# A decoder layer with latent attention: queue order, causal mask of the maxima, and order on GpSimd

## The edit

In six parts:

- SyncE issues the operand copies of group n+2 ahead of the copy of the maxima of group n+1.
- The causal mask of the maxima is no longer accumulated by a matmul of TensorE; VectorE adds a mask tile and takes the maximum in one `tensor_tensor_reduce` per head (16 instructions a group in place of 11). The sign is turned when ScalarE copies the row.
- GpSimd divides and splits group n-1 ahead of all three `add_keys` of group n; VectorE's four reciprocals are moved ahead accordingly (after fills 1, 2, 3, 4 in place of 2, 4, 6, 8).
- The sums of the rotation are written in place (`rot`), without the second buffer `rEO`.
- The values of batch 0 are projected after the first maxima, and the first key tile before kpe.
- TensorE adds the later sums ahead of the last piece of the output projection.

```diff
-INVERT_AT = (2, 4, 6, 8)
+LOWEST = -3.0e38
+INVERT_AT = (1, 2, 3, 4)
...
             def operands(k):
                 sp.wait_ge(s_rope, 2 * k + 2)
-                spread(QT[0:HALF, :, :], rEO[:, 0, :], k)
-                spread(QT[HALF:ROPE, :, :], rEO[:, 1, :], k)
+                spread(QT[0:HALF, :, :], rot[:, 0, :], k)
+                spread(QT[HALF:ROPE, :, :], rot[:, 1, :], k)
...
             for n in range(GROUPS):
-                if n + 1 < GROUPS:
-                    maxima(n + 1)
                 if n + 2 < GROUPS:
                     sp.wait_ge(s_st, NF * (n + 1))
                     operands(n + 2)
+                if n + 1 < GROUPS:
+                    maxima(n + 1)
...
+            g.memset(masked.ap(), 0.0).then_inc(s_cst, 1)
...
+            g.affine_select(out=masked[:, SEQ - P:], in_=masked[:, SEQ - P:], compare_op=ALU.is_ge, fill=MASKED, base=0,
+                            pattern=[[-1, P]], channel_multiplier=1).then_inc(s_cst, 1)
...
             def rope_sums(k):
                 pool.wait_ge(s_tv, pj.count["O", k])
-                if k > 0:
-                    pool.wait_ge(s_qk[(k - 1) % 2], QK_DONE * ((k + 1) // 2))
-                g.tensor_tensor(out=rEO[:, 0, :], in0=rot[:, 0, :], in1=rot[:, 2, :], op=ALU.subtract).then_inc(s_rope, 1)
-                g.tensor_tensor(out=rEO[:, 1, :], in0=rot[:, 1, :], in1=rot[:, 3, :], op=ALU.add).then_inc(s_rope, 1)
+                g.tensor_tensor(out=rot[:, 0, :], in0=rot[:, 0, :], in1=rot[:, 2, :], op=ALU.subtract).then_inc(s_rope, 1)
+                g.tensor_tensor(out=rot[:, 1, :], in0=rot[:, 1, :], in1=rot[:, 3, :], op=ALU.add).then_inc(s_rope, 1)
...
-                add_keys(n, 1)
                 if n > 0:
                     divide(n - 1)
-                add_keys(n, 2)
-                if n > 0:
                     split(n - 1)
-                add_keys(n, 3)
+                for j in range(1, TB):
+                    add_keys(n, j)
...
             def rope_E(k):
                 ps = tile("E", k)
                 if k > 0:
-                    dve.wait_ge(s_rope, 2 * k)
+                    dve.wait_ge(s_qk[(k - 1) % 2], QK_DONE * ((k + 1) // 2))
...
-                v.tensor_reduce(out=negmax[:, block_, heads[0]:heads[0] + n],
-                                in_=MX[i % 2][:, 0:n * w].rearrange("p (h k) -> p h k", h=n), axis=AX.X, op=ALU.max,
-                                negate=True).then_inc(s_nm, 1)
+                for x, h in enumerate(heads):
+                    part = MX[i % 2][:, x * w:(x + 1) * w]
+                    last = v.tensor_tensor_reduce(out=part, in0=part, in1=masked[:, SEQ - w:], scale=1.0, scalar=LOWEST,
+                                                  op0=ALU.add, op1=ALU.max, accum_out=negmax[:, block_, h:h + 1])
+                last.then_inc(s_nm, 1)
...
-                a.copy(negs[:, :], ps[0:GROUP, :]).then_inc(s_ts, 1)
+                a.activation(negs[:, :], ps[0:GROUP, :], ACT.Copy, scale=-1.0).then_inc(s_ts, 1)
...
-                    te.matmul(ps[:, x * w:(x + 1) * w], QT[0:QK, slot, block_ * P:w].bitcast(F32R),
-                              KT[0:QK, slot, 0:w].bitcast(F32R), start=(x == 0), stop=False)
-                te.matmul(ps[:, 0:n * w].rearrange("p (h k) -> p h k", h=n)[:, :, block_ * P:w], identb[:, :],
-                          maskb[:, :].unsqueeze(1).to_broadcast([P, n, P]), start=False, stop=True).then_inc(s_mx, 1)
+                    last = te.matmul(ps[:, x * w:(x + 1) * w], QT[0:QK, slot, block_ * P:w].bitcast(F32R),
+                                     KT[0:QK, slot, 0:w].bitcast(F32R), start=True, stop=True)
+                last.then_inc(s_mx, 1)
...
                 if out:
                     output(w, 2)
+                later_sums(n)
+                if out:
                     output(w, 3)
-                later_sums(n)
```

More of the change, by code:

```diff
@@ L66, in __init__ @@
         self.order = [("xT", 0, c) for c in range(DC)]
-        self.order += [("qa", 0), ("E", 0), ("O", 0), ("N", 0), ("ckv", 0), ("kpe", 0), ("K", 0)]
-        self.order += [("V", 0, t) for t in range(TB)] + [(kind, 1) for kind in "EONK"] + [("NEG", 0)]
+        self.order += [("qa", 0), ("E", 0), ("O", 0), ("N", 0), ("ckv", 0), ("K", 0), ("kpe", 0)]
+        self.order += [(kind, 1) for kind in "EONK"] + [("NEG", 0)] + [("V", 0, t) for t in range(TB)]
         for n in range(GROUPS):
@@ L149, in attention_block @@
         rot = sb("rot", [P, 4, SEQ])
-        rEO = sb("rEO", [P, 2, SEQ])
         nst = sb("nst", [P, SEQ])
@@ L159, in attention_block @@
         negmax = sb("negmax", [P, TB, GROUP])
+        masked = sb("masked", [P, SEQ])
         negs = sb("negs", [GROUP, SEQ])
@@ L258, in _ @@
             g.memset(ones32.ap(), 1.0).then_inc(s_cst, 1)
-            pool.wait_ge(s_cst, 5)
+            g.memset(masked.ap(), 0.0).then_inc(s_cst, 1)
+            pool.wait_ge(s_cst, 6)
             g.affine_select(out=identb.ap(), in_=identb.ap(), compare_op=ALU.not_equal, fill=1.0, base=0,
@@ L499, in _ @@
             rope_kpe(0)
-            copy_odd("V", 0, V)
             rope_E(1)
@@ L503, in _ @@
             ln1_stats(1)
+            dve.wait_ge(s_cst, 9)
             for f in range(NF):
                 neg_max(0, f)
+            copy_odd("V", 0, V)
             do = Chain(dve, s_chain)
@@ L640, in _ @@
             keys(0)
-            copy_tile(V[:, 0, :], "V", 0, 0)
-            copy_tile(V[:, 2, :], "V", 0, 2)
             queries(1)
@@ L645, in _ @@
             maxima(0)
+            copy_tile(V[:, 0, :], "V", 0, 0)
+            copy_tile(V[:, 2, :], "V", 0, 2)
             act.wait_ge(s_pad, 2)
@@ L820, in output @@
                 te.matmul(ps[:, :], low, wo_high[:, c, :], start=False, stop=True).then_inc(s_pj, 1)
-            pe.wait_ge(s_cst, 7)
+            pe.wait_ge(s_cst, 8)
             xT_tiles(0)
@@ L829, in _ @@
             ckv(0)
+            key(0)
             kpe(0)
-            key(0)
-            for t in range(TB):
-                values_tile(0, t)
             for kind in "EON":
@@ L840, in _ @@
             shifts(0)
+            for t in range(TB):
+                values_tile(0, t)
             for n in range(GROUPS):
```

## The computation

```python
# x: (4, 512, 512) f32; 16 heads, query/key width 96 = 32 (nope) + 64 (rope), value width 32
def attention(x, Wqa, Wqb, Wkva, Wkvb, Wo):
    q = (x @ Wqa @ Wqb).reshape(b, n, h, 96)
    ckv = x @ Wkva                                  # 128 compressed + 64 for k_pe
    k_pe = broadcast_over_heads(ckv[..., 128:])
    kv = (ckv[..., :128] @ Wkvb).reshape(b, n, h, 64)
    k_nope, v = kv[..., :32], kv[..., 32:]
    qf = concat(q_nope, rope(q_pe)); kf = concat(k_nope, rope(k_pe))
    scores = einsum('bnhd,bmhd->bhnm', qf, kf) / sqrt(96)
    scores = where(tril, scores, lowest)            # causal mask
    out = einsum('bhnm,bmhd->bnhd', softmax(scores), v)
    return out @ Wo

x = x + attention(layernorm(x))
x = x + experts_by_token_id(layernorm(x))           # 4 experts, one per token
x = x + top2_of_8_experts(layernorm(x)) + shared    # folded into one expert stage
```

## Baseline

| quantity | value |
|---|---|
| time, median of 3 runs | 1197.54 us |
| time of the profiled execution | 1186.33 us |
| span of the profiled execution | 1183.5 us |
| PE (TensorE) busy | 1005.6 us, 85% |
| DVE (VectorE) busy | 461.7 us, 39% |
| POOL (GpSimd) busy | 374.7 us, 32% |
| ACT (ScalarE) busy | 315.1 us, 27% |
| DVE negated maxima (line 462) | 111.2 us in 176 instructions |
| PE causal mask of the maxima (line 764), from 100 to 760 us | 40.6 us in 151 instructions |
| mean granted clock of TensorE | 0.921 of full speed |

### Profiler output for the unedited kernel

The page is one execution under the profiler, slowest core; times in us unless marked ns, Lnnn a source line. Parts: engine busy times, 40 slices in busy tenths (PEclk is TensorE's granted clock), DMA queues, the critical chain, the costliest instruction groups (busy, mean ns, idle before and its releaser), DMA issues. The chain is left out here.

```text
span 1183.5 us, 14522 instructions
## 1 busy us (share of the span) xinstructions
PE 1005.6 (85%) x4114; PEld 536.6 (45%) x4115; DVE 461.7 (39%) x914; ACT 315.1 (27%) x596; POOL 374.7 (32%) x351
## 2 busy tenths in 40 slices
PE   4789978999789997887962999939978999999993
PEld 2345534444444453433432888723433444444441
DVE  4455435654556464444444323246355100000000
ACT  1123312223222232222223333312311232333331
POOL 2534223444334444133353000033035122222222
PEclk9899989999898998888885999959999999999997
DMA  7722144330443323444122333324267345555542
GB/s 275 165 71 61 30 98 81 66 66 22 99 84 66 66 53 70 82 102 102 70 98 89 107 119 121 124 80 160 89 216 271 133 92 94 94 94 94 94 85 35
DMA packets 50812, 118.93 MB, mean 100 GB/s; under 512 B 6160, under 2 KB 6160, under 8 KB 48976
## 3 DMA queue, kind: packets, MB, share of 16 engines
q1 hardware_dynamic: 28464, 64.10, 22.2%
q0 software_dynamic: 11216, 29.76, 11.3%
q10 hardware_dynamic: 11088, 24.52, 6.0%
HBM read 47.18 MB, written 50.07 MB: 82 GB/s over the span
## 5 line engine op out<-in xcount | busy, mean ns | idle before, releaser
L786 PE MATMUL scoresT<-QT,KT 97*128 97x128 f32 (+3 forms) x512 | 180.0, 461 | 3.5 <-DMA QT<-negs 3.5
L604 ACT ACTIVATE PT<-scoresT 128x512 f32<-128x512 f32 (+1 forms) x176 | 98.4, 559 | 242.6 <-PE scoresT L788 239.4
L462 DVE TENSOR_REDUCE negmax<-maxima 128x1 f32<-128x384 f32 (+3 forms) x176 | 111.2, 633 | 124.8 <-PE maxima L764 124.0
L1199 PE MATMUL c_H<-w,c_xT 128*128 x312 | 143.1, 601 | 0.5
L762 PE MATMUL maxima<-KT,QT 96*128 96x128 f32 (+3 forms) x256 | 90.9, 410 | 32.2 <-issue 23.1
L1254 DVE TENSOR_TENSOR c_a<-c_H,c_sil 128x256 f32<-128x256 f32 x51 | 21.6, 424 | 221.6 <-ACT c_sil L1235 221.6
L786 PEld LDWEIGHTS scoresT<-QT,KT 97*128 97x128 f32 x512 | 86.8, 201 | 45.9 <-issue 28.9
L1199 PE MATMUL c_Y<-w,c_aT 128*128 (+1 forms) x204 | 96.2, 594 | 1.8 <-ACT c_aT L1241 0.9
L275 POOL TENSOR_TENSOR rEO<-rot 128x512 f32<-128x512 f32 x16 | 20.3, 1272 | 210.6 <-DVE rot L445 210.6
L762 PEld LDWEIGHTS maxima<-KT,QT 96*128 96x128 f32 x256 | 46.5, 207 | 87.5 <-issue 69.3
L1199 PEld LDWEIGHTS c_H<-w,c_xT 128*128 128x128 f32 x312 | 56.1, 190 | 61.0 <-issue 59.7
(11 more groups left out here) (228 smaller groups left out, 1606.4 us busy)
## 6 DMA issues: line engine op xcount, KB each, us to landing
xn<-xs_c SPq DMA_DIRECT2D x39, 288.0 KB, 3.3
xs_c<-pad ACTq DMA_DIRECT2D x36, 288.0 KB, 2.5
QT<-rEO SPq DMA_DIRECT2D x32, 256.0 KB, 6.1
w<-in_w SPq DMA_DIRECT2D x8, 1024.0 KB, 5.1
xn<-xs_b SPq DMA_DIRECT2D x19, 256.0 KB, 2.6
ys_b<-xn ACTq DMA_DIRECT2D x19, 256.0 KB, 2.0
xs_b<-pad ACTq DMA_DIRECT2D x18, 256.0 KB, 3.1
w<-in_w SPq DMA_DIRECT2D x9, 512.0 KB, 3.4
```

The costliest lines, as they stand in the source:

```text
L462: v.tensor_reduce(out=negmax[:, block_, heads[0]:heads[0] + n], in_=MX[i % 2][:, 0:n * w].rearrange("p (h k) -> p h k", h=n), axis=AX.X, o ...
L604: a.activation(PT[j][:, heads[0]:heads[-1] + 1, :], ST[i % 2][:, 0:len(heads) * w].rearrange("p (h q) -> p h q", q=w), ACT.Exp).then_inc(s ...
L786: te.matmul(ps[:, x * w:(x + 1) * w], KT[0:QROW + 1, slot, j * P:(j + 1) * P], QT[0:QROW + 1, slot, j * P:], start=(x == 0), stop=False)
L1199: last = self.nc.tensor.matmul(out, l, r, start=(c == 0 and n == 0), stop=(c == chunks - 1 and n == len(terms) - 1))
```

## Timing with the edit

Faster: a run takes 5.8% less time than it did.

The changed kernel takes 1125.9 us (median of 4 runs, 1124.84 to 1130.48) against 1195.91 us of the kernel before (median of 4 runs, 1193.03 to 1201.51). The ratio is 0.9417, with a 95% interval of 0.9372 to 0.9462: faster by 70 us, or 5.8%. The profiled execution took 1124.84 us; its span is 1123.1 us.

The account below looks back on a forecast made before the run. The prediction took TensorE to set the attention's pace, its few waits paid in full. Its terms, 16 + 27 + 10 + 4 - 2 - 5 = 50 us, taken from 1197.5 us gave 1147 us, range 1115 to 1178 us.

Parts of the forecast that it names:

- the masks: Attention, TensorE: dropping the mask matmuls saves 0.92 us a group at 0.23 us per 512 columns, about 16 us gained.
- the wait for the low part: Output projection: the low part, divided and split ahead of the key sums, is ready in time; 27 of 30.6 us gained.
- 10 us of waits: Maxima's first fill: operand copies issued earlier mostly arrive in time; 10 of 23.1 us gained, since kpe still delays some.
- 4 us of clock: Maxima's first fill: the halved clock that follows such a gap is avoided too, 4 us gained.
- 2 us for VectorE: Masked maxima on VectorE: 16 instructions in place of 11, each at most 0.69 us, with slack; 2 us lost.
- a late copy of the maxima: SyncE's queue: the maxima's copy, behind a megabyte of operands, may come late in some groups; 5 us lost.
- The strongest way to the other side: Scores: late maxima's copy makes 14 groups wait 5 us, plus 3 by clock; about 1250 us; chance of slower 0.06.

## Afterwards

### Why the prediction was right, and where its sum was wrong

The prediction was 50 us less than 1197.5 us, or 1147 us with a range of 1115 to 1178 us. The time came to 1125.9 us, so direction and range held, but the gain was 70 us. The main cause was the smallest net term of the prediction. Its terms were 16 us for the masks, 27 us for the wait for the low part, 10 us of waits and 4 us of clock for the order of the copies, less 2 us for VectorE and 5 us for a late copy of the maxima.

**The main cause is the order of the copies in SyncE's queue.** Put alone into the kernel before, it gave a ratio of 0.969 (0.963 to 0.975), 37 us; taken back from the changed kernel it cost 42 us, to 1166.5 us, more than either other part. With the old order the operand copies were issued only behind the copy of the maxima, which waits for the whole chain of maxima; around 440 us the last of them went out at 440.89 us, and TensorE stood until 451.44 us, 10.5 us later. With the new order they are issued when the scores have released their slots, and in the group around 430 us the first of them goes out 3.1 us ahead of the transposes of the maxima (428.45 against 431.56 us), where it went out 2.0 us behind them before (437.97 against 435.98).

**The step that failed is the sum for this order.** The prediction counted 10 us of waits and 4 us of clock gained and 5 us lost by a late maxima's copy, 9 us net. It left out the 7.8 us that stood in the list of waits of the kernel before under another releaser, the key copy:

```profile
PE maxima L762 <- DMA KT<-kst: 7.8, 2, 5.0
PE scoresT L786 <- DMA QT<-negs: 3.5, 1, 3.5
```

Of the other 23.1 us it counted 10, since the key copy of a new batch has to wait for `kpe` (the part of the keys that all heads share) and holds the maxima's copy behind it. That happens, but in three places and at 6.3 us. And it took the waits of the kernel before for what the order is worth, where they were 48.8 us in the changed kernel with the old queue order put back alone. The late copy of the maxima was a real cost and larger than forecast: the scores wait 23.2 us for it, in 8 places of at most 4.1 us. The strongest way to the other side, 5 us in each of 14 groups because the maxima's copy lands late behind the operands, thus had the right mechanism and three times the size (70 us). Six of the eight waits, 18.3 us, stand where 1.5 MB of operand copies in place of 1 MB are ahead of the maxima's copy.

**The clock was under-counted.** The prediction put 4 us on it, and the profiles show about 15: up to the last output projection TensorE's busy time fell by 37.1 us, of which the masks are about 22. In the kernel before, around the wait of 6.56 us that ends at 451.44 us, windows of 2 us show (us, length, busy time of PE, PEld, DVE, ACT and POOL with counts; then the granted clock, the DMA share and GB/s):

```profile
446.00:448.00 2.00, 0.00 (x0) 0.00 (x0) 0.00 (x0) 0.00 (x0) 1.70 (x2) 0.81 1.05 131
448.00:450.00 2.00, 0.00 (x0) 0.00 (x0) 0.00 (x0) 0.00 (x0) 0.03 (x1) 0.50 1.06 209
450.00:452.00 2.00, 0.56 (x3) 0.60 (x4) 0.00 (x0) 0.00 (x0) 0.00 (x0) 0.50 0.99 373
452.00:454.00 2.00, 2.00 (x6) 1.17 (x6) 0.69 (x1) 0.00 (x0) 0.00 (x0) 0.50 0.37 145
...
456.00:458.00 2.00, 2.00 (x4) 0.77 (x3) 0.98 (x3) 0.00 (x0) 0.00 (x0) 0.63 0.00 0
```

TensorE stands, the clock falls to 1.2 GHz (0.50), and work resumes at that level. The Trainium skill ("TensorE: Matmul & The Clock Gate", "Part 1: The HAM clock gate (the "warmup" mystery)") says that the lower clock is the resting state and activity lifts it to 2.4 GHz; these rows agree, while a stretch of another run, in the last section, stayed low through 24 us of full work. Counted in windows of 1 us with a granted clock under 0.8, the attention had 113 us at the lower level before and 55 us after; 75 us with the queue order alone and 109 us when that order was taken back, 86 us with GpSimd's order alone and 73 us when that one was taken back. With the queue order alone TensorE's busy time fell by 12.8 us with the same instructions, so the clock was a third of that part's 37 us; with GpSimd's order alone it fell by 17.3 us.

**The order on GpSimd was over-counted.** The prediction took the 30.6 us that the output projection waited for the low part almost whole, 27 us. The waits did vanish. But this wait stood in the way of others: without it the maxima's copy has less time to land (waits of 23.2 us, against 6.5 us with the old GpSimd order put back), and with the old queue order the waits before the maxima grew from 30.9 to 49.1 us. Its part was 16 us when taken back (1142.7 us) and 22 us alone (1173.7 us), and in the profiles idle time was only 8.9 us of either; the rest was busy time, by the clock. The step that failed is that waits of one engine in two places were added as if they were independent.

**The masks were under-counted.** The prediction had 0.92 us a group, 16 us in all, from one mask of 512 columns (0.23 us) and in proportion to the columns. The wide mask does cost 0.24 us, but a 128-column mask costs 0.12 us, and eight of the eleven are such: 1.35 us a group in the timelines, 22 us, and 25 us by the ratio with the masks put back alone (18 us when made alone in the kernel before). The mechanism was right and the unit price wrong.

**VectorE was no obstacle, as forecast.** The masked maximum of 512 columns takes 0.70 us where the reduction took 0.69; 16 instructions a group in place of 11 bring VectorE's whole busy time from 461.7 to 477.3 us, and TensorE's waits for them from 2.0 to 4.8 us: 2.8 us, where 2 us were forecast. TensorE also waits 4.3 us for VectorE's addition (before: none) and 3.2 us for its rotation (before: 0.9), but they belong to the other parts in the main: with the mask put back on TensorE they are still 3.2 and 3.2 us.

**The idle time came out right by luck.** The prediction's terms for waits make 27 + 10 - 2 - 5 = 30 us, and the profiles show 29.9 us less idle time up to the last output projection. But 65.0 us of waits went (30.6 for the low part, 30.9 before the maxima, 3.5 for the first copy of the maxima), and 35 us came in their place, the 23.2 us for the maxima's copy and some 12 us of smaller ones. A term that was too large and one that was too small cancelled, so that what the sum lacked, 17 us in these profiles, lies in the masks (22 for 16) and the clock (15 for 4).

The parts alone gave 3.1 + 1.8 + 1.5 = 6.4%, all together 5.8%; taken back one by one, 3.5 + 1.3 + 2.1 = 6.9 points. Within the intervals these agree. The rotation in place, the later values of batch 0 and the earlier sums were not tried by themselves; what the three parts explain leaves no gain that would have to be theirs, but the intervals would hide one or a loss of about 1 point, 12 us. The start shows no gain: the transposes of the second group's maxima begin at 81.13 us after and at 79.87 us before.

### What to carry to other kernels

Look in a shared copy queue for a copy that waits long for its data and holds back others that could start. Here the order of the queue was worth 37 to 42 us, although the short copy then landed late behind 1 to 1.5 MB of operands and cost 23.2 us of new waits. Do not add the waits of one engine: a wait that is removed shortens the time that the next transfer has to land (here 30.6 us went and 18.2 came back), and an estimate has to redo the second wait with the earlier arrival. Price a small matmul by the distance of the starts around one of the same shape, including the instruction behind it (0.12 us for 128 columns here, where proportion said 0.06), and price a wait of TensorE with the stretch of lower clock that follows it.

### What was not expected of the hardware

Waits of 2.31 us were followed by a fall of the clock, but not always. The output projection of the kernel before waited twelve times for the low part, eleven times for 2.31 to 2.57 us. Ten of these eleven waits were followed by 4 to 7 us at the lower level (around 116, 191 and 331 us, for example), but none was in the group of 254 to 293 us, whose mean granted clock was 1.00 with the same 2.31 us.

In the run with the mask back on TensorE a wait of 2.36 us for the maxima's copy was followed by about 24 us at the lower level, though TensorE was busy without a gap, where the changed kernel had none after 2.43 us in the same place. Windows of the run with the mask back:

```profile
522.00:526.00 4.00, 4.00 (x13) 2.46 (x12) 0.69 (x1) 1.47 (x3) 0.00 (x0) 0.50 0.01 2
...
530.00:534.00 4.00, 4.00 (x11) 2.12 (x10) 2.97 (x5) 0.98 (x2) 0.00 (x0) 0.50 0.00 0
...
538.00:542.00 4.00, 4.00 (x12) 2.48 (x12) 0.69 (x1) 0.91 (x2) 3.14 (x1) 0.50 0.00 0
```

That group took 36.39 us where the changed kernel's took 24.50 us. Why the clock stayed low there is open; it is one execution, and part of what this kernel lost in its profile is this stretch. It is not the only one: in the run with SyncE's order taken back, TensorE worked without a gap from 542 to 558 us at 0.50, behind a wait of 7.78 us.

`tensor_tensor_reduce` runs as two instructions, a custom one and a read of the accumulator of 0.14 us, which overlap the next: in the changed kernel four heads of 128 columns start 0.21 to 0.25 us apart.
